# GpSimd's gathers tied to the slots that VectorE makes

## The chip, the cores and the metric

The program runs on one core of one Trainium2 chip. Its time is the device time of one execution in microseconds (us). Five engines are named below: TensorE (PE, with its weight loads as PEld), VectorE (DVE), ScalarE (ACT), GpSimd (POOL) and SyncE (SP), which issues most of the DMA transfers. Each engine works through its own list of instructions in order and waits on semaphores (counters) for the others.

## The reference, cut to what matters

```python
x: (12500, 64) float32;  src, dst: (400000,) int32, sorted by dst;  edge_attr_64: (400000, 64)
msg = x[src] + edge_attr_64
agg = segment_sum(msg, dst, 12500)
h = relu(agg @ W1 + b1)
out = layernorm(x + h @ W2 + b2)
```

Each edge takes the row of its source node, adds its own row of 64 numbers, and all edges of one destination are summed. A small two-layer network and a normalisation over the 64 columns follow.

## The kernel before, in words

The 400,000 edges are cut into 625 chunks of 640 (5 tiles of 128 edges). The sum over edges is a matrix product with a one-hot matrix of destinations, which VectorE makes by comparison (L876, `mark`). The edge rows of every chunk are loaded by SyncE (`gmsg`, `cmsg`) and go through TensorE this way (L1126, `products`). The node rows are treated in two ways.

**Counted chunks.** For the first 440 chunks no node row is fetched edge by edge. Instead the kernel counts how often each source node stands in each destination's list, and multiplies the counts by `x`, which stays on chip. The counting is cut into 622 **slots**. For a slot VectorE makes two one-hot matrices, `oh_lo` (L937) and `oh_key` (L941), in `make_slot`; the second adds one to the semaphore `slot_made`. TensorE multiplies them (L1144, `count_piece`), ScalarE copies the counts out (L725), and TensorE multiplies them by `x` (L1161, `multiply`). There are three buffers for a slot's matrices, so VectorE is at most three slots ahead of TensorE.

**Gathered chunks.** For the last 185 chunks GpSimd fetches the node rows: five gathers (indirect DMAs, L614, `gather`) a chunk, 925 in all, each 128 rows into `xmsg`. `xmsg` holds five chunks, so the first gather of a chunk waits until TensorE has used the chunk five before (semaphore `summed`, L609). At most three gathers are under way: a gather waits until the one three before it has landed (semaphores `landed`, `IN_FLIGHT = 3`, L612). TensorE's `products` wait for all five.

**Groups of slots.** Every 15 slots or so a new table of edges is needed. VectorE finds where it begins (L831, `run_at`), GpSimd loads it by another indirect DMA (L623, `records`, 42 of them), standing in the same list as the gathers, and VectorE turns it into `lows` and `keys` (L839, L841, `subtract`), for which it waits until the load has landed. This happens two slots after the load's place in GpSimd's list.

**What sets the order.** A planner, `timeline`, gives every slot a time and puts each gather at a slot: `GATHERS_AT[s]`. Slot 0 has 18 gathers, slots 1 to 7 have 12 together, and 616 slots have one or more, nearly always one or two. `JOBS_AT[s]` says at which slot TensorE uses a pair of chunks, two to six slots after the pair's last gather. These lists set only the order of the instructions inside each engine's list. Before the change GpSimd's loop over the slots has no wait on the slots: the next gather begins as soon as its `landed` and `summed` allow.

Of the kernel before, what the change touches and what calls it, by code (L numbers as in the profile page):

```python
# [122 lines left out]
def timeline(units, slots, groups, gathered, counted):  # L123

    cost = [x.n * (67 + 51 * x.width) + 290 for x in slots]
    S, total = len(slots), sum(cost)
    FIRST, LAST = 45.0, 20.0 + PACE * gathered
    begin, run = [], 0
    for c in cost:
        begin.append(FIRST + (LAST - FIRST) * run / total)  # L130
        run += c
    chunk = (LAST - 20.0) / gathered
    gathers_at = [[] for _ in range(S + 1)]
    s = 0
    for g in range(5 * gathered):
        while s < S and begin[s] < 20.0 + chunk * g / 5:
            s += 1
        gathers_at[s].append(divmod(g, 5))
    pairs = [(20.0 + chunk * (k + 2) + 5.0, "gather", k) for k in range(0, gathered - 1, 2)]
    pairs += [(42.0 + (LAST - 42.0) * (i + 1.) / counted, "count", i) for i in range(0, counted - 1, 2)]  # L140
    pairs.sort()
    jobs_at = [[] for _ in range(S + 1)]
    s = 0
    for q in range(0, len(pairs), 2):
        while s < S and begin[s] < pairs[min(q + 1, len(pairs) - 1)][0]:
            s += 1
        for k, (_, kind, i) in enumerate(pairs[q:q + 2], q):
            jobs_at[s] += [(2 * k, kind, i), (2 * k + 1, kind, i + 1)]
    kind, i = ("gather", gathered - 1) if gathered % 2 else ("count", counted - 1)
    jobs_at[S].append((2 * len(pairs), kind, i))  # L150
    return gathers_at, jobs_at


def build(nc, x, src, dst, edge_attr, w1, b1, w2, b2, out):
# [24 lines left out]
    def width_of(kind, i):  # L179
# [21 lines left out]
    REC = 3 * FINE  # L201
    RUN = P // FINE
    PAD = max(0, max(RANGES[r // P][1] + RUN * j + RUN for r, (_, _, j) in enumerate(WINDOWS)) - CFINE)
    assert PAD <= 5 * P
    DENSE = [u for u, x in enumerate(UNITS) if max(x.passes) * P > TOP]
    single = lambda g: len({(w, j) for _, w, j in WINDOWS[g * P:g * P + P]}) == 1 and all(
        n - m == w for (m, w, _), (n, _, _) in zip(WINDOWS[g * P:g * P + P], WINDOWS[g * P + 1:g * P + P]))
    LISTED = next(g for g in range(GROUPS) if all(single(k) for k in range(g, GROUPS)))
    LIST = LISTED * P
# [22 lines left out]
    GATHERS_AT, JOBS_AT = timeline(UNITS, SLOTS, GROUPS, GCH, CCH)  # L232
# [43 lines left out]
    with ExitStack() as ctx:  # L276
# [3 lines left out]
        def sem(name):  # L280
            return ctx.enter_context(nc.semaphore(name))
# [120 lines left out]
        slot_made, piece_used, iotas_set = sem("slot_made"), sem("piece_used"), sem("iotas_set")  # L402
# [171 lines left out]
        def _(pool):  # L574
# [31 lines left out]
            def gather(k, j):  # L606
                t = k % XSLOTS
                if j == 0 and k >= XSLOTS:
                    pool.wait_ge(summed, PLACE["gather", k - XSLOTS] + 1)  # L609
                q = k * TILES + j  # L610
                if q >= IN_FLIGHT:
                    pool.wait_ge(landed[q % IN_FLIGHT], 16 * (q // IN_FLIGHT))  # L612
                at, of = t * TILES + j, k * TILES + j
                pool.indirect_dma_start(xmsg[:, at * D:(at + 1) * D], None, x,  # L614
                                        bass.IndirectOffsetOnAxis(ap=idx_t[:, of:of + 1], axis=0)
                                        ).then_inc(landed[q % IN_FLIGHT], 16)

            def load_records(g):
                pool.wait_ge(run_ready, g + 1)
                pool.wait_ge(records_out, 48)  # L620
                if g >= 2:
                    pool.wait_ge(tables_turned, g - 1)
                pool.indirect_dma_start(records[g % 2][:, :], None, record_dram,  # L623
                                        bass.IndirectOffsetOnAxis(ap=run_at[g % 2][:, 0:1], axis=0)
                                        ).then_inc(records_in[g % 2], 16)

            pool.wait_ge(taken["idx"], NTURNS["idx"])
            for s in range(NS + 1):
                for g in SEARCH.get(s - 3, []):
                    load_records(g)  # L630
                for k, j in GATHERS_AT[s]:
                    gather(k, j)
                    if (k, j) == (2, 4):
                        for g in range(EARLY_GROUPS):
                            load_records(g)
# [647 lines left out]
```

## Time and profile before

| | us |
|---|---|
| median of 3 runs (lowest, highest) | 1440.9 (1431.23, 1441.21) |
| the profiled execution, its own time | 1444.28 |
| its span, first to last instruction | 1442.5 |
| busy: PE, DVE, POOL, ACT | 1218.0, 1212.9, 966.1, 738.9 |

The trace gives each instruction's start and length. "Idle before" is the time in which the engine had nothing running before an instruction, and what ended it. The chain of waits follows the end of the program back, at each step to what released it: a piece "DMA xmsg" there runs from the start of a gather to its landing, and "issue" is time in which the engine waited for nothing that the profile shows. A wait that an instruction carries itself has no row; a wait in a separate instruction has one, under the engine's sequencer (POOLq).

### The profile page before, as it was taken

Reading aid. Unit: us, or ns where it says so; the run is one execution under the profiler, and the core shown is the slowest. Engines: PE = TensorE matmul, PEld = TensorE weight load, DVE = VectorE, ACT = ScalarE, POOL = GpSimd, SP = SyncE. Lnnn points to the kernel's source line nnn. Section 1 sums busy time; section 2 is a strip of 40 time slices with the busy share of each in tenths; the row PEclk is TensorE's granted clock in tenths of the full one; section 3 lists DMA queues with packets and bytes.
Section 4 is the critical chain, followed back from the end, with each engine's and each line's share of the span. In section 5 each row is a group of like instructions: output and inputs, shape, how many; then the busy total and the mean of one; then the engine's idle time right before and its main releaser. Section 6 shows DMA issues by size and latency. Waiting matters only on the chain.

```text
span 1442.5 us, 46133 instructions
## 1 busy us (share of the span) xinstructions
PE 1218.0 (84%) x18752; PEld 1110.6 (77%) x18753; DVE 1212.9 (84%) x2701; ACT 738.9 (51%) x935; POOL 966.1 (67%) x1045
## 2 busy tenths in 40 slices
PE   1258778888898989889888989999999999999994
PEld 1157668787788878888888878888898888988863
DVE  5299988887899989989998978988898999898555
ACT  3644423233355555545545556666666666666342
POOL 5477777767777777777766677666667677666432
PEclk8556697888999998999998999999999999999997
DMA  6635444444444444444444434444434443444412
GB/s 170 144 82 137 117 112 125 115 116 106 132 107 120 117 129 106 120 114 107 124 108 106 124 95 112 108 117 111 105 102 124 105 122 103 106 107 116 94 45 60
DMA packets 150054, 161.06 MB, mean 112 GB/s; under 512 B 42291, under 2 KB 134035, under 8 KB 149507
## 3 DMA queue, kind: packets, MB, share of 16 engines
q1 hardware_dynamic: 118229, 123.61, 29.4%
q0 software_dynamic: 31616, 34.50, 13.0%
q8 instruction: 151, 2.47, 0.7%
q14 instruction: 58, 0.48, 0.1%
HBM read 153.06 MB, written 4.93 MB: 110 GB/s over the span
## 4 chain that ended last, share of the span: by engine, by line
PE 26%; DMA 23%; POOL 23%; issue 17%; DVE 8%; ACT 2%; DVEq 1%; POOLq 0%; SPq 0%; ACTq 0%
DMA xmsg<-in_x,idx_t 22%; POOL xmsg L614 21%; PE sums_ps L1161 12%; PE counted_ps L1144 7%; PE chunk_ps L1126 6%; DVE oh_key L941 2%; DVE oh_lo L937 2%; ACT counts L725 2%; POOL records L623 1%; DMA records<-edge_records,run_at 1%; DVE counts L950 1%; POOL x_parts L663 1%; DMA lists<-in_src 1%; DVEq L889 1%; DVE lists L906 1%
## 5 line engine op out<-in xcount | busy, mean ns | idle before, releaser
L614 POOL DMA_INDIRECT xmsg<-in_x,idx_t x925 | 886.5, 958 | 376.8 <-issue 229.2
L725 ACT CAST counts<-counted_ps 128x784 bf16<-128x784 f32 (+2 forms) x728 | 617.1, 865 | 475.7 <-PE counted_ps L1144 471.4
L1144 PE MATMUL counted_ps<-oh_key,oh_lo 128*128 128x98 bf16 (+1 forms) x5264 | 581.8, 233 | 130.6 <-DVE oh_key L941 89.4
L1161 PE MATMUL sums_ps<-x_parts,counts 128*128 128x193 bf16 (+3 forms) x4900 | 630.5, 254 | 0.6
L1144 PEld LDWEIGHTS counted_ps<-oh_key,oh_lo 128*128 128x128 bf16 x5264 | 384.1, 103 | 186.8 <-DVE oh_key L941 123.8
L937 DVE TENSOR_TENSOR oh_lo<-chunk_ps,tables 128x768 bf16<-128x768 f16 (+3 forms) x622 | 443.1, 712 | 57.4 <-PE counted_ps L1144 46.6
L1161 PEld LDWEIGHTS sums_ps<-x_parts,counts 128*128 128x128 bf16 (+3 forms) x4900 | 457.0, 118 | 5.3 <-issue 3.8
L941 DVE TENSOR_TENSOR oh_key<-chunk_ps,tables 128x1176 bf16<-128x1176 f16 (+2 forms) x622 | 458.2, 737 | 0.0
L1126 PE MATMUL chunk_ps<-onehot,cmsg 128*64 128x16 f32 (+4 forms) x4400 | 167.9, 222 | 5.7 <-DVE lists L906 3.9
L1126 PEld LDWEIGHTS chunk_ps<-onehot,cmsg 128*64 128x64 f32 x4400 | 154.0, 147 | 21.9 <-issue 8.5
L876 DVE TENSOR_TENSOR onehot<-chunk_ps,rel_t 128x480 f32<-128x480 f32 (+6 forms) x313 | 134.5, 471 | 4.9
L906 DVE TENSOR_TENSOR lists<-lists,chunk_ps 64x48 f32 (+6 forms) x625 | 113.6, 182 | 25.2 <-PE chunk_ps L1126 9.9
L700 ACT ACTIVATE tables<-turn_ps,zero 128x512 f16<-128x512 f32 x42 | 28.9, 687 | 129.3 <-PE turn_ps L1096 127.0
L1126 PE MATMUL chunk_ps<-onehot,gmsg 128*64 128x48 f32 (+3 forms) x1850 | 83.1, 243 | 6.9 <-DMA xmsg<-in_x,idx_t 3.5
L1126 PEld LDWEIGHTS chunk_ps<-onehot,gmsg 128*64 128x64 f32 x1850 | 73.0, 156 | 15.0 <-issue 11.1
L1126 PE MATMUL chunk_ps<-onehot,xmsg 128*64 128x48 f32 (+3 forms) x1850 | 81.0, 240 | 0.0
L1126 PEld LDWEIGHTS chunk_ps<-onehot,xmsg 128*64 128x64 f32 x1850 | 73.3, 156 | 0.0
L839 DVE COPY lows<-records 128x128 f16<-128x128 f16 x42 | 9.4, 224 | 71.2 <-DMA records<-edge_records,run_at 71.2
L623 POOL DMA_INDIRECT records<-edge_records,run_at x42 | 39.7, 945 | 31.4 <-DVE run_at L831 15.9
L663 POOL TENSOR_TENSOR x_parts<-x_parts,keys 128x512 f32<-128x512 f32 (+2 forms) x14 | 13.1, 935 | 37.4 <-DVE keys L1053 37.3
L826 DVE TENSOR_SCALAR_CACHE_REDUCE less_b<-most_b,node_t 128x846 bf16<-128x846 int16 (+41 forms) x42 | 34.9, 832 | 1.4 <-issue 1.4
L1095 PE MATMUL turn_ps<-ident,keys 128*128 128x128 f32 x42 | 15.5, 370 | 17.7 <-issue 14.8
(111 smaller groups left out, 444.8 us busy)
## 6 DMA issues: line engine op xcount, KB each, us to landing
cmsg<-in_edge_attr SPq DMA_DIRECT2D x440, 160.0 KB
gmsg<-in_edge_attr SPq DMA_DIRECT2D x185, 160.0 KB
xmsg<-in_x,idx_t POOLq DMA_INDIRECT x925
out_nodes<-x_parts SPq DMA_DIRECT2D x11, 256.0 KB, 2.6
edge_records<-counts SPq DMA_DIRECT2D x1, 1500.0 KB
lists<-in_src SPq DMA_DIRECT2D x1, 1400.0 KB
lists<-in_dst SPq DMA_DIRECT2D x1, 1400.0 KB
records<-edge_records,run_at POOLq DMA_INDIRECT x42
```

Of the source, the lines that this page charges most:

```text
L614: pool.indirect_dma_start(xmsg[:, at * D:(at + 1) * D], None, x, bass.IndirectOffsetOnAxis(ap=idx_t[:, of:of + 1], axis=0)).then_inc(lande ...
L623: pool.indirect_dma_start(records[g % 2][:, :], None, record_dram, bass.IndirectOffsetOnAxis(ap=run_at[g % 2][:, 0:1], axis=0)).then_inc(r ...
L700: nc.scalar.activation(tables[g % TABLES][:, :, :], turn_ps[:, 0:2 * P].unsqueeze(2).broadcast_to([P, 2 * P, 2]), ACT.Relu, bias=zero[:, 0 ...
L725: nc.scalar.copy(to.rearrange("p h (m n) -> p h m n", m=m), ps.rearrange("p m (n h) -> p h m n", h=HI)).then_inc(unit_kept, 1)
L826: nc.vector.tensor_scalar(less_b[:, 0:b - a], most_b[g % 2][:, 0:b - a], node_t[:, g:g + 1], 0.0, ALU.is_lt, ALU.add, accum_out=found[g % ...
L876: nc.vector.tensor_tensor(onehot[place // 2 % OSLOTS][:, 0:n * w].rearrange("p (j n) -> p j n", j=n), node_ps[:, 0:w].unsqueeze(1).broadca ...
L906: nc.vector.tensor_tensor(to, to, pair_ps[place // 2 % 2][place % 2 * D:(place % 2 + 1) * D, 0:w], ALU.add).then_inc(added, 1)
L937: nc.vector.tensor_tensor(oh_lo[s % RING][:, 0:n * P].rearrange("p (k n o) -> p k n o", k=n, o=2), lo_ps.rearrange("p (n o) -> p n o", o=2 ...
L941: nc.vector.tensor_tensor(oh_key[s % RING][:, 0:n * w].rearrange("p (k n o) -> p k n o", k=n, o=2), key_ps[:, 0:w].rearrange("p (n o) -> p ...
L1126: mm = nc.tensor.matmul(pair_ps[place // 2 % 2][half * D:(half + 1) * D, 0:w], of[:, j * D:(j + 1) * D], onehot[place // 2 % OSLOTS][:, (h ...
L1144: mm = nc.tensor.matmul(unit_ps[u][:, col:col + slot.key_cols], oh_lo[s % RING][:, n * P:(n + 1) * P], oh_key[s % RING][:, n * slot.key_co ...
L1161: mm = nc.tensor.matmul(sums_ps[0:n, 0:XC], counts[b % 2][:, h * P:h * P + n], x_parts[:, h * XC:(h + 1) * XC], start=(h == 0), stop=(h == ...
```

## The change

Before the gathers of a slot `s`, GpSimd waits until VectorE has made the slot before it: `slot_made >= s` counts the slots 0 to s-1. Slot 0 has no such wait, and neither has a slot without gathers. Loads of `records` stand ahead of the wait of their slot.

```diff
             for s in range(NS + 1):
                 for g in SEARCH.get(s - 3, []):
                     load_records(g)
+                if s and GATHERS_AT[s]:
+                    pool.wait_ge(slot_made, s)
                 for k, j in GATHERS_AT[s]:
                     gather(k, j)
                     if (k, j) == (2, 4):
```

The limit of three gathers under way is in the kernel before as well and is unchanged. No instruction changes its place; the waits do. In the lists below the names behind "waits" stand in the order of the compiled program: where there are several, the last is carried by the gather itself and those ahead of it stand in one separate wait instruction in front of the gather.

GpSimd's list near the start, at slots 2 to 5; before:

```order
L614 DMA xmsg<-in_x,idx_t 128x64 [waits landed2]
L614 DMA xmsg<-in_x,idx_t 128x64 [waits landed0]
L614 DMA xmsg<-in_x,idx_t 128x64 [waits landed1]
L614 DMA xmsg<-in_x,idx_t 128x64 [waits landed2]
L614 DMA xmsg<-in_x,idx_t 128x64 [waits landed0]
L614 DMA xmsg<-in_x,idx_t 128x64 [waits landed1,summed]
L614 DMA xmsg<-in_x,idx_t 128x64 [waits landed2]
```

and now:

```order
L614 DMA xmsg<-in_x,idx_t 128x64 [waits landed2,slot_made]
L614 DMA xmsg<-in_x,idx_t 128x64 [waits landed0]
L614 DMA xmsg<-in_x,idx_t 128x64 [waits landed1,slot_made]
L614 DMA xmsg<-in_x,idx_t 128x64 [waits landed2]
L614 DMA xmsg<-in_x,idx_t 128x64 [waits landed0,slot_made]
L614 DMA xmsg<-in_x,idx_t 128x64 [waits landed1,summed,slot_made]
L614 DMA xmsg<-in_x,idx_t 128x64 [waits landed2]
```

The first gather of a slot now carries the wait for the slot itself, and its wait for a landing has moved into a separate instruction ahead of it.

GpSimd's list around a load of `records` (`tables_turned` and `run_ready` are what that load waits for); before:

```order
L614 DMA xmsg<-in_x,idx_t 128x64 [waits landed1,summed]
L614 DMA xmsg<-in_x,idx_t 128x64 [waits landed2]
L614 DMA xmsg<-in_x,idx_t 128x64 [waits landed0]
L614 DMA xmsg<-in_x,idx_t 128x64 [waits landed1]
L614 DMA xmsg<-in_x,idx_t 128x64 [waits landed2]
L623 DMA records<-edge_records,run_at 128x384 [waits tables_turned,records_out,run_ready]
L614 DMA xmsg<-in_x,idx_t 128x64 [waits landed0,summed]
L614 DMA xmsg<-in_x,idx_t 128x64 [waits landed1]
```

and now:

```order
L614 DMA xmsg<-in_x,idx_t 128x64 [waits landed1,summed]
L614 DMA xmsg<-in_x,idx_t 128x64 [waits landed2,slot_made]
L614 DMA xmsg<-in_x,idx_t 128x64 [waits landed0,slot_made]
L614 DMA xmsg<-in_x,idx_t 128x64 [waits landed1,slot_made]
L614 DMA xmsg<-in_x,idx_t 128x64 [waits landed2]
L623 DMA records<-edge_records,run_at 128x384 [waits tables_turned,records_out,run_ready]
L614 DMA xmsg<-in_x,idx_t 128x64 [waits landed0,summed,slot_made]
L614 DMA xmsg<-in_x,idx_t 128x64 [waits landed1]
```

The load keeps its place and its waits, and stands behind gathers that now wait for slots. Over the whole list, 742 gathers carried their wait for a landing themselves before and 180 had it in a separate instruction; now 245 carry it and 677 have it separate, so 497 have changed over. Where `summed` already implies the slot, no wait for the slot is left (62 gathers).

## Rows read from the trace of the kernel before

**Rows 1.** The page: the span.

```profile
span 1442.5 us, 46133 instructions
```

**Rows 2.** Two stretches: us, busy (count) of each engine, PEclk, DMA share, GB/s.

```profile
135.00:845.00 710.00, 617.55 (x10302) 571.74 (x10301) 630.12 (x1387) 322.74 (x398) 505.65 (x537) 0.89 0.44 116
845.00:1345.00 500.00, 471.32 (x7111) 433.36 (x7109) 444.33 (x1058) 321.55 (x431) 345.15 (x367) 0.99 0.42 108
```

**Rows 3.** The chain of waits by line, of 135 to 845 us, then of 845 to 1345.

```profile
by line: DMA xmsg<-in_x,idx_t 33.1%; POOL xmsg L614 32.1%; issue 20.8%; PE sums_ps L1161 3.0%; POOL records L623 1.9%; PE counted_ps L1144 1.9%; PE chunk_ps L1126 1.7%; DVE oh_key L941 1.4%; DMA records<-edge_records,run_at 1.4%; DVE oh_lo 
...
by line: PE sums_ps L1161 26.3%; PE counted_ps L1144 15.4%; PE chunk_ps L1126 13.3%; POOL xmsg L614 12.2%; DMA xmsg<-in_x,idx_t 10.2%; issue 10.1%; ACT counts L725 4.4%; DVE oh_key L941 1.9%; PE turn_ps L1172 0.8%; POOL records L623 0.8%; D
```

**Rows 4.** L839 up to 850 us, its idle time before (us, times), then from 850 on.

```profile
L839 DVE COPY lows<-records x30: 130/195/426, 65.6 to 846.9; 128x128 f16<-128x128 f16 x30
...
  DMA records<-edge_records,run_at: 71.2, 23
...
L839 DVE COPY lows<-records x12: 173/184/347, 891.4 to 1333.0; 128x128 f16<-128x128 f16 x12
```

**Rows 5.** TensorE's products of gathered chunks: busy, mean ns, idle before them.

```profile
L1126 PE MATMUL chunk_ps<-onehot,gmsg 128*64 128x48 f32 (+3 forms) x1850 | 83.1, 243 | 6.9 <-DMA xmsg<-in_x,idx_t 3.5
```

**Rows 6.** The gathers, 135 to 845 us: min/median/max ns; idle before them, us, times.

```profile
L614 POOL DMA_INDIRECT xmsg<-in_x,idx_t x511: 938/944/997, 134.2 to 843.1; - x171
...
  DMA xmsg<-in_x,idx_t: 65.9, 105
```

**Rows 7.** The same of 845 to 1345 us.

```profile
L614 POOL DMA_INDIRECT xmsg<-in_x,idx_t x354: 938/944/977, 845.6 to 1344.4; - x177
...
  DMA xmsg<-in_x,idx_t: 39.7, 64
```

**Rows 8.** The chain at 255 us (start, us, what): a landing awaited in a separate instruction.

```profile
255.69 3.75 DMA xmsg<-in_x,idx_t
...
259.46 0.02 POOLq L612
259.48 0.72 issue
260.20 0.94 POOL xmsg L614
```

**Rows 9.** The chain at 308 us: a landing that the gather itself awaits.

```profile
308.10 4.15 DMA xmsg<-in_x,idx_t
312.26 0.26 issue
```

**Rows 10.** The chain at 504 us: a separate wait that is met already.

```profile
504.30 0.94 POOL xmsg L614
...
505.50 0.02 POOLq L612
505.52 0.03 issue
505.55 0.94 POOL xmsg L614
```

**Rows 11.** The separate waits of the gathers, the whole span.

```profile
L612 POOLq EVENT_SEMAPHORE  x180: 17/17/17, 78.2 to 1338.9; - x180
```

**Rows 12.** Gathers begun by 88.5 us; slots made by 88.5 and by 98.4 us.

```profile
L614 POOL DMA_INDIRECT xmsg<-in_x,idx_t x30 | 37.6, 1253 | 35.8 <-DMA xmsg<-in_x,idx_t 19.9 <-ACT idx_t L686 9.6 <-issue 6.4
L941 DVE TENSOR_TENSOR oh_key<-chunk_ps,tables 128x1176 bf16<-128x1176 f16 x6 | 4.5, 757 | 0.0
L941 DVE TENSOR_TENSOR oh_key<-chunk_ps,tables 128x1176 bf16<-128x1176 f16 x8 | 6.1, 756 | 0.0
```

**Rows 13.** Gathers begun by 979.2 us; slots made by 988.0 us.

```profile
L614 POOL DMA_INDIRECT xmsg<-in_x,idx_t x668 | 644.0, 964 | 277.1 <-issue 165.0 <-DMA xmsg<-in_x,idx_t 96.7 <-ACT idx_t L686 9.6
L941 DVE TENSOR_TENSOR oh_key<-chunk_ps,tables 128x1176 bf16<-128x1176 f16 (+2 forms) x422 | 310.6, 736 | 0.0
```

**Rows 14.** In order of time at 914 us: a load of records, and its reader.

```profile
914.41 0.94 POOL L623 DMA_INDIRECT records<-edge_records,run_at  x1 [2.44 <-DVE run_at L831]
...
922.66 0.27 DVE L839 COPY lows<-records 128x128 f16<-128x128 f16 x1
```

**Rows 15.** The chain at 844 us: such a load, from its start to its landing.

```profile
844.33 2.56 DMA records<-edge_records,run_at
```

## The prediction, as it was put on record before the result was known

> **What bounds the kernel now.** I read the page first (span 1442.5 us [rows 1]), then the table by stretches, the chain of waits of each stretch, the gathers' own waits, and the chain piece by piece. The reader is to see that there are two kernels in time, one bound by GpSimd's gathers and one not.
>
> From 135 to 845 us neither TensorE nor VectorE is full: 617.55 and 630.12 us busy of 710 [rows 2]. The chain of waits there lies on gathers: their landings 33.1%, their own time 32.1%, and most of the 20.8% "issue" between them [rows 3]. GpSimd's list leaves no room: 511 gathers of 0.944 us [rows 6], each behind a pause of 0.30 us (rows 8 and 9 show the special cases; 1.25 from start to start is the ordinary one [rows 10]), make 636 us. The 26 loads of records in the stretch (537 instructions less 511 gathers [rows 2, 6]) at 1.25 us are 32 us. Waiting for landings took 65.9 us in 105 cases [rows 6], of which 105 x 0.30 is the ordinary pause, so 34 us more. The sum is 702 of 710 us. What the end feels of this is mainly not TensorE waiting for gathers, which is only 3.5 us in all [rows 5], but VectorE waiting for records, loaded from the same list: 71.2 us in 23 cases, all of them before 850 us [rows 4].
>
> From 845 to 1345 us TensorE is 471.32 of 500 us busy [rows 2], the chain is mostly TensorE's [rows 3], and VectorE never waits for records [rows 4]. GpSimd's list is 354 gathers at 1.244, 13 loads at 1.25, and 39.7 - 64 x 0.30 = 20.5 us of landings [rows 2, 7]: 477 of 500 us, 23 us of room. There it runs ahead of the slots.
>
> **The change part by part.** The added line moves no instruction. It adds a condition, and it changes how another is waited for.
>
> *Term 1, the start.* 18 gathers stand at slot 0 and 12 at slots 1 to 7, so the 31st stands at slot 8. By 88.5 us 30 are begun, but 6 slots made, and the eighth is there only by 98.4 [rows 12]. The 31st begins up to 9.8 us later than it could now. Queued behind it are all gathers and the first loads of records. Until 134.2 us, 30 more gathers begin (925 less 511 and 354 is 60 [rows 6, 7]), 1.52 us apart, against 1.25 at the least, so 30 x 0.27 = 8 us could be made up, but landings take part of that. What is left at 135 us passes on, since GpSimd is full from there. Between 0 and 9.8 I take **+5 us**.
>
> *Term 2, the wait that moves, 135 to 845 us.* Up to here the slots are mostly ahead of the gathers (GpSimd is what is late), so the new wait itself should be met when it is reached. But a gather carries one wait itself, and 497 of the 922 gathers that wait for a landing (54%) now carry the slot and have the landing in a separate instruction; such instructions go from 180 [rows 11] to 677. The trace prices both forms. Where a gather itself awaits the landing, it begins 0.26 us after it (308.10 + 4.15 = 312.26, then 0.26) [rows 9]. Where a separate instruction does, it begins 0.76 us after it (255.69 + 3.75 = 259.44, next gather at 260.20) [rows 8]. A separate wait that is met already costs nothing: from 504.30 to 505.55 is 1.25 us [rows 10]. So each late landing in the separate form costs 0.50 us more. Of the 105 late ones [rows 6], 54% are 57, and 57 x 0.50 = **+28 us**. Landings that now come 0.26 to 0.76 us before the gather cost a part too, while of two late ones close together the second is partly covered; I let these stand against each other. The lower end is 0, if the delays run into waits that exist anyway. Cover: VectorE's slots are late next, since its records come 28 us later by the end of the stretch.
>
> The rows' 0.50 us can be set against a rule. The Trainium skill, page "DMA: Bandwidth & Descriptors", section "Anatomy of one DMA — SWDGE (gpsimd) path", puts the sequencer's dispatch at about 50 ns; as an estimate from that page, term 2 would be a tenth of what the rows give. The page "Perfetto Trace Analysis", section "DMA Instruction — SWDGE (GPSIMD)", has a gather decoded first and then waiting in a queue for its semaphores; by that, a wait in an instruction ahead holds the decoding back too, and the trace agrees with that direction.
>
> *Term 3, 845 to 1345 us.* Here the new wait does hold GpSimd: the 669th gather stands at slot 422 and began at 979.3 us, with 422 slots made only by 988.0 [rows 13]: 8.7 us later, the largest case there. The gathers can bear it, as TensorE uses a pair of chunks two to six slots after its last gather (mostly three to five), and a slot takes about 2.1 us (414 slots from 98.4 to 988.0 [rows 12, 13]). The records bear less: a load at 914.41 is read at 922.66 [rows 14] and takes about 2.56 us to land [rows 15], so 5.7 us are spare, and a delay of 5 or so fits while 8.7 does not. VectorE's lead of up to three slots covers part of what is left. The separate waits cost 64 x 0.54 x 0.50 = 17 us of GpSimd's time [rows 7], within its 23 us of room. I take **+5 us**, between 0 (all fits) and 17 (none does, since work can't be done ahead any more).
>
> After 1345 us there are no gathers and nothing changes.
>
> Sum: 5 + 28 + 5 = 38 us. The profiled execution took 1444.3 us, so 1482.3. It lies 3.4 us over the median of the runs shown, so I forecast 1479. With the ends of the terms, 0 to 9.8, 0 to 28 and 0 to 17, the sum goes from 0 to 55: 1441 to 1496.
>
> **The rivals.**
>
> *Nothing passes on.* The price of the separate wait is real on GpSimd but ends in other waits, and only the lost lead counts: 5 + 5, so 1451. For it: TensorE hardly ever waits for a gather [rows 5]. Against: 702 of 710 us [rows 2, 6] leave the list nowhere to lose time. Chance 0.15.
>
> *The change does nothing.* Where slots are ahead, the wait is met; where gathers are ahead, they had time; landings are early enough: 1441, by 3 either way. For it: separate waits that are met are free [rows 10]. Against: 105 late landings [rows 6]. Chance 0.10.
>
> *Not slower: spacing helps the landings.* One or two gathers a slot with a pause between could mean fewer of them under way beside the edge loads, and so faster landings: pieces of 3.75 and 4.15 us [rows 8, 9] stand against 2.56 for a load of records [rows 15]. The place is 135 to 845 us. A late landing costs 34/105 = 0.33 us beyond the pause now and 0.33 + 0.27 = 0.60 after, so it breaks even when the late ones fall from 105 to 57; at 30 it gains 34 - 18 = 16 us, less term 1: 1430. Against: GpSimd is late there, so the new wait should not space anything. Chance 0.07.
>
> *Worse: the second stretch becomes bound by gathers too*, terms 1 and 3 at their upper ends: 1496, and beyond if records come late in most of the 13 groups. Chance 0.08.
>
> **How the numbers follow.** My forecast has 0.60, with its own range of 1462 to 1490. The range of 8 in 10, 1446 to 1496, leaves out the kernel unchanged, the one not slower, and a little above. One per cent, 14 us, is about what a measurement can tell from no change: 1426 and 1455 are the borders. Faster: half of the rival that is not slower, 0.03. Within: the rest of it, the change that does nothing, and two thirds of the one where nothing passes on, 0.24. Slower: 0.73.
>
> **What would show it.** Term 2: 677 separate waits on L612; in the chain, pieces of 0.72 "issue" behind them far more often; GpSimd's waiting for landings well over 65.9 us in a stretch that has become some 28 us longer at the same work; VectorE waiting for records more than 71.2 us. Term 1: 30 gathers begun by about 98 us rather than 88.5. Term 3: waits of gathers for L941 after 850 us, and some waits of L839 there, where there were none. I am wrong if the late landings become fewer, or if the first stretch is as long as before with all those separate waits in it.

## The result, and the profile after

The changed kernel takes 1481.15 us (median of 10 runs, 1472.14 to 1489.17), the kernel before 1440.55 in the same sets of runs. The ratio is 1.0287, 95% interval 1.0259 to 1.0315: 2.9% or 41 us slower. The forecast was 1479. A cost or a gain in microseconds is, here and below, the ratio's share of the kernel before in the same set of runs; the plain difference of two medians can lie up to 3 us beside it.

The profiled execution is a short one of its kind (1474.89 us) and the one of before a long one (1444.28), so the two traces lie 31 us apart and not 41, and what the traces show is told in those 31.

The page of the changed kernel: the span; the chain by engine; the gathers, TensorE's products of gathered chunks, and VectorE's `lows` (busy, mean ns, idle before, what ended it). The two added lines move L839 to L841 and so on.

```profile
span 1473.1 us, 46630 instructions
...
PE 33%; DMA 23%; DVE 18%; issue 14%; POOL 8%; ACT 3%; DVEq 1%; POOLq 0%; SPq 0%; ACTq 0%
...
L614 POOL DMA_INDIRECT xmsg<-in_x,idx_t x925 | 887.3, 959 | 430.8 <-issue 182.4
...
L1128 PE MATMUL chunk_ps<-onehot,gmsg 128*64 128x48 f32 (+3 forms) x1850 | 83.1, 243 | 12.3 <-DMA xmsg<-in_x,idx_t 9.2
L841 DVE COPY lows<-records 128x128 f16<-128x128 f16 x42 | 9.7, 232 | 101.3 <-DMA records<-edge_records,run_at 101.1
```

The same line of the gathers before:

```profile
L614 POOL DMA_INDIRECT xmsg<-in_x,idx_t x925 | 886.5, 958 | 376.8 <-issue 229.2
```

The gathers themselves take as long as before; what grew is the idle time in front of them, from 376.8 us to 430.8. VectorE's waiting for records grew from 71.2 us [rows 4] to 101.1, which is 30 us, nearly the whole difference of the traces. TensorE's waiting for gathers, 3.5 us before [rows 5], is still only 9.2.

Where VectorE waits for them: L841 up to 870 us, and from there on (before, [rows 4]).

```profile
L841 DVE COPY lows<-records x29: 129/195/445, 66.0 to 828.9; 128x128 f16<-128x128 f16 x29
...
  DMA records<-edge_records,run_at: 84.4, 24
...
L841 DVE COPY lows<-records x13: 195/195/407, 873.1 to 1363.3; 128x128 f16<-128x128 f16 x13
...
  DMA records<-edge_records,run_at: 16.6, 11
```

Before, no load read after 850 us came late; now 11 of 13 do, by 1.5 us each. (The first of the 13 is the counterpart of the last early one before, read at 846.9.)

The table by stretches, as in [rows 2]: in 710 us TensorE gets 21 us less of its work done, VectorE 22 us less; in the later 500 us both do what they did.

```profile
135.00:845.00 710.00, 596.56 (x9875) 554.34 (x9873) 608.05 (x1335) 304.94 (x378) 493.04 (x523) 0.88 0.43 111
845.00:1345.00 500.00, 469.82 (x7159) 431.91 (x7156) 444.09 (x1055) 320.21 (x428) 338.51 (x359) 1.00 0.42 110
```

So most of the time goes in the first stretch. The ends of some of VectorE's slots, taken from the two traces, say the same:

| slots made | before, us | after, us | later by |
|---|---|---|---|
| 26 | 135.6 | 137.1 | 1.5 |
| 51 | 190.6 | 197.4 | 6.9 |
| 151 | 395.1 | 407.9 | 12.8 |
| 251 | 626.8 | 645.6 | 18.8 |
| 351 | 853.6 | 879.9 | 26.2 |
| 451 | 1039.2 | 1062.1 | 22.9 |
| 551 | 1221.8 | 1250.6 | 28.8 |
| 622 | 1352.9 | 1381.9 | 29.0 |

By slot 351 the changed kernel is 26.2 us late, and between slots 451 and 551 it loses another 6.

The separate wait instructions of the gathers, the 30 gathers begun by 98.4 us (by 88.5 before, [rows 12]), and the chain at 628 us, where a landing is awaited in a separate instruction:

```profile
L612 POOLq EVENT_SEMAPHORE  x677: 17/17/43, 68.4 to 1380.4; - x170
```

```profile
L614 POOL DMA_INDIRECT xmsg<-in_x,idx_t x30 | 43.2, 1439 | 39.9 <-DMA xmsg<-in_x,idx_t 18.7 <-ACT idx_t L688 10.2 <-issue 6.1
```

```profile
628.63 3.60 DMA xmsg<-in_x,idx_t
632.23 0.02 issue
632.25 0.02 POOLq L612
632.27 0.72 issue
632.99 3.61 DMA xmsg<-in_x,idx_t
```

The gather at 632.99 begins 0.76 us after the landing at 632.23, the price of the separate form in [rows 8]. In the trace 615 gathers carry the wait for a slot, one for each slot after slot 0 that has gathers. So no such wait was left out of the compiled program: the 62 gathers named ahead of the prediction wait for `summed` without being the first of their slot, and had none.

What ended the gathers' idle time between 135 and 845 us (us, times):

```profile
L614 POOL DMA_INDIRECT xmsg<-in_x,idx_t x497: 938/944/990, 134.6 to 843.1; - x166
...
  DMA xmsg<-in_x,idx_t: 67.9, 137
  DVE oh_key L943: 35.5, 55
```

This view has to be read with care. A gather that waits for a landing and a slot is put down to the update that came last before it, whatever value it waits for. Counted from the events in the trace, only 12 of the 500 gathers from the 76th to the 575th begin right after the slot that they wait for (0.20 to 0.35 us behind it, or 0.70 to 0.85). The landings, counted the same way over the 61st to the 571st gather: before, 57 gathers began 0.25 to 0.30 us after a landing that they carried, and 24 began 0.75 to 0.80 us after one awaited ahead of them; now 17 and 86.

### The profile page after: what moved, and what is told of

It reads as the page before. It is cut to its first block, busy times and chain, and to the rows that moved or that the text cites. A ratio compares the mean times of both kernels' runs of the same rounds, so it can differ in the third digit from the quotient of the medians.

```text
span 1473.1 us, 46630 instructions
## 1 busy us (share of the span) xinstructions
PE 1223.6 (83%) x18752; PEld 1117.7 (76%) x18753; DVE 1214.5 (82%) x2701; ACT 738.7 (50%) x935; POOL 966.9 (66%) x1045
## 4 chain that ended last, share of the span: by engine, by line
PE 33%; DMA 23%; DVE 18%; issue 14%; POOL 8%; ACT 3%; DVEq 1%; POOLq 0%; SPq 0%; ACTq 0%
DMA xmsg<-in_x,idx_t 16%; PE sums_ps L1163 14%; PE counted_ps L1146 9%; PE chunk_ps L1128 8%; POOL xmsg L614 7%; DVE oh_key L943 7%; DVE oh_lo L939 6%; DMA records<-edge_records,run_at 6%; ACT counts L727 2%; DVE onehot L878 2%; DVE lists L908 1%; DVEq L891 1%; DVE counts L952 1%; POOL x_parts L665 1%; DMA lists<-in_src 1%
## 5 line engine op out<-in xcount | busy, mean ns | idle before, releaser
L614 POOL DMA_INDIRECT xmsg<-in_x,idx_t x925 | 887.3, 959 | 430.8 <-issue 182.4
L1128 PE MATMUL chunk_ps<-onehot,cmsg 128*64 128x16 f32 (+4 forms) x4400 | 171.0, 224 | 5.8 <-DVE lists L908 4.2
L1128 PEld LDWEIGHTS chunk_ps<-onehot,cmsg 128*64 128x64 f32 x4400 | 157.0, 150 | 22.3 <-issue 9.5
L841 DVE COPY lows<-records 128x128 f16<-128x128 f16 x42 | 9.7, 232 | 101.3 <-DMA records<-edge_records,run_at 101.1
```

The lines of the kernel that those rows point to most:

```text
L1128: mm = nc.tensor.matmul(pair_ps[place // 2 % 2][half * D:(half + 1) * D, 0:w], of[:, j * D:(j + 1) * D], onehot[place // 2 % OSLOTS][:, (h ...
```

## The experiments

Two theories stood against each other. **W**: the form of the landing wait costs most. **H**: holding GpSimd back to the slots costs the time. All runs of one set ran on one chip beside the kernel before; ratios are to that.

**The slot wait in the separate instruction.** The gather carries its landing wait as before:

```diff
                 if q >= IN_FLIGHT:
                     pool.wait_ge(landed[q % IN_FLIGHT], 16 * (q // IN_FLIGHT))
+                if slot:
+                    pool.wait_ge(slot_made, slot)
...
-                for k, j in GATHERS_AT[s]:
-                    gather(k, j)
+                for n, (k, j) in enumerate(GATHERS_AT[s]):
+                    gather(k, j, s if n == 0 else 0)
```

> The same waits for the slots as the change, but each gather keeps the form in which it waited for its landing before (742 carry it themselves), and the wait for the slot stands in the separate instruction. Theory W (the form of the landing wait costs most): the 0.50 us falls away from the late landings and is paid only where the slot itself is late; 10 to 22 us over the kernel before instead of 40. Rival H (holding GpSimd back to the slots costs the time, in whatever form): as the change, 35 to 45 us over.

Measured: 1453.07 us against 1431.25, ratio 1.0158 (1.0130 to 1.0186), 23 us. The same conditions in another form cost little more than half of the change's 41 us. H alone falls, but this lies just above the 10 to 22 that W gave, and well above the 10 us that the prediction gave the holding. A slot that comes late is paid at the dearer price here: such a gather begins 0.76 to 0.79 us after its slot, and in the changed kernel, where it carries the wait for the slot, 0.26.

**Landing waits separate, nothing held.**

```diff
+                if s > 6 and GATHERS_AT[s]:
+                    pool.wait_ge(slot_made, s - 6)
```

> GpSimd waits for the slot seven before (slot_made >= s - 6), which is always made by then, so nothing is held; but 492 more gathers have their landing wait in a separate instruction. Theory W: 20 to 28 us over the kernel before, all of it gained before slot 350. Rival H: no difference.

Measured: 1457.91 against 1431.25, ratio 1.0190 (1.0161 to 1.0220), 27 us, within what W gave. Its gathers, its `lows`, and one of the reasons given for the gathers' idle time (us, times, longest):

```profile
L614 POOL DMA_INDIRECT xmsg<-in_x,idx_t x925 | 886.0, 958 | 400.0 <-issue 170.2 <-DMA xmsg<-in_x,idx_t 163.6 <-DVE oh_key L943 47.8
```

```profile
L841 DVE COPY lows<-records 128x128 f16<-128x128 f16 x42 | 9.0, 214 | 83.5 <-DMA records<-edge_records,run_at 83.4
```

```profile
POOL xmsg L614 <- DVE oh_key L943: 47.8, 101, 2.7
```

The idle time before the gathers rises without any holding (376.8 us before). This execution and the traced one of before come from different sets of runs. Their traces lie only 12 us apart, and so do their waits for records (83.4 and 71.2). The last row cannot be true as it stands: this kernel awaits a slot seven back. It shows that "<-DVE oh_key" in the profile after is largely a landing wait under another name.

**The first slots alone, the late slots alone, the middle alone.** Each is the first experiment with the slot wait at some slots only:

```diff
-                    gather(k, j, s if n == 0 else 0)
+                    gather(k, j, s if n == 0 and s < 25 else 0)
```

> The wait for the slot only at slots 1 to 24, with the landing waits as in the kernel before. Term 1 alone: 5 to 10 us over the kernel before, all of it by slot 50 and kept from there. Rival: the lead at the start is worth nothing, within 2 us.

> The wait for the slot only from slot 348 on, with the landing waits as in the kernel before. Term 3 without the separate landing waits: 0 to 7 us over the kernel before, after slot 450. Rival: the second stretch loses all its lead and becomes bound by gathers, 15 us or more.

> The wait for the slot only at slots 25 to 347, with the landing waits as in the kernel before. The prediction took nothing for the holding in this stretch, because gathers are late against the slots there: 0 to 3 us over the kernel before. If the holding bites there too, 5 to 10 us, which with the first and the late slots would make up the 22 us of the run with the slot waits separate.

Measured: the first slots 1438.31 against 1431.25, ratio 1.0053 (1.0037 to 1.0069), 7.6 us; the late ones (`s >= 348`) 1438.76, ratio 1.0042 (1.0018 to 1.0065), 6 us; the middle (`25 <= s < 348`) 1451.72 against 1440.81, ratio 1.0094 (1.0077 to 1.0111), 13.5 us. The lead at the start is worth something, and the late stretch does not become bound by gathers. The middle was dearer than either expectation.

Where the time goes can be read from four traces of one chip, by the ends of VectorE's slots. Up to slot 347 the run that holds the late slots alone is the kernel before in all its waits, so the others can be set against it. The run with separate landing waits is not later than it at slot 51, and 24.6 us later at slot 351. The run that holds the first slots is 5.4 us later at slot 51 and 7.0 at slot 351; from slot 25 on its waits are those of the kernel before. Against it, the run that holds the late slots loses 4.6 us between slots 451 and 551. These are the places that were expected. They are single executions, so a few microseconds of each may be chance.

The middle: with the slot wait separate at all slots, the trace is 11.0 us later at slot 351 than with the first slots alone. Of the 500 gathers from the 76th to the 575th, 15 begin right after their slot there, and waited 9.8 us together beyond the ordinary pause of 0.30 us, of which 15 x 0.50 = 7.5 us is the price of the form. In the trace of the middle alone there are 11 such gathers with 5.3 us, and it is 4.5 us later than the kernel before at slot 351. That trace is of the shortest of its executions, 1444.53 us, so it can't show the other 8 of the 13.5 us.

**The change without the holding in the middle.**

```diff
-                    pool.wait_ge(slot_made, s)
+                    pool.wait_ge(slot_made, s - 6 if 25 <= s < 348 else s)
```

> The change, but at slots 25 to 347 GpSimd waits for the slot seven before (always made), so that the landing waits stay separate there and nothing is held. If the holding in the middle, 13 us alone, and the separate landing waits cover each other, this is as slow as the change, 37 to 43 us over the kernel before. If they add up, it is 25 to 31 us over.

Measured: 1472.25 against 1435.33, ratio 1.0276 (1.0238 to 1.0313), 40 us. That is the change's ratio within both intervals. Next to the separate landing waits the holding in the middle adds nothing that can be told from the 41 us, where the intervals leave some 5 us open.

**Landings carried always.** The kernel before, with `summed` awaited behind the landing, so that it is the one in the separate instruction:

```diff
-                if j == 0 and k >= XSLOTS:
-                    pool.wait_ge(summed, PLACE["gather", k - XSLOTS] + 1)
                 q = k * TILES + j
                 if q >= IN_FLIGHT:
                     pool.wait_ge(landed[q % IN_FLIGHT], 16 * (q // IN_FLIGHT))
+                if j == 0 and k >= XSLOTS:
+                    pool.wait_ge(summed, PLACE["gather", k - XSLOTS] + 1)
```

> The kernel before, but where a gather waits for a landing and for TensorE (summed) as well, it carries the landing and has summed in the separate instruction: none of 922 landings is awaited in a separate instruction, before it was 180. Theory W: 4 to 9 us under the kernel before, gained before slot 350 (40 late landings of this form in all, some 20 in the first stretch, 0.50 us each). Rival: the form matters only by chance, no difference.

Measured: 1425.53 against 1438.24, ratio 0.9909 (0.9886 to 0.9933), 13 us faster. The direction is W's, the size is more than expected. The idle time before the gathers falls from 376.8 us in the kernel before to 353.2:

```profile
L614 POOL DMA_INDIRECT xmsg<-in_x,idx_t x925 | 887.2, 959 | 353.2 <-issue 241.1 <-DMA xmsg<-in_x,idx_t 95.2 <-ACT idx_t L686 9.8
```

**Four under way**, in the kernel before, in the change, and with the separate landing waits that hold nothing:

```diff
-IN_FLIGHT = 3
+IN_FLIGHT = 4
```

> The kernel before with IN_FLIGHT = 4. Theory W: landings are late only because three gathers of 1.25 us (3.75 us) are hardly longer than a landing takes; with four nearly none is late, the waits for landings in the first stretch (34 us beyond the pauses) go, and the kernel is 20 to 37 us under the kernel before. Rival: four under way land slower, since the bytes and the edge loads are the same, and nothing is gained.

> The change with IN_FLIGHT = 4. Theory W: no landing is late, so the separate form costs nothing; only the holding is left, 12 to 22 us over the run with four under way and without the change, and so under the kernel before. Rival H (the holding costs all): 35 to 45 us over the run with four under way.

> The landing waits in the separate form, nothing held (slot_made >= s - 6), and four gathers under way. Theory W: the form costs only where landings are late; with four they are not, so the 26 us that it cost with three shrink to 0 to 4 us over the run with four under way (30 to 35 under the kernel before). Rival: the separate instruction costs time of its own at each of 492 gathers, 20 us or more over the run with four.

Measured: four alone 1404.42 against 1438.24, ratio 0.9766 (0.9745 to 0.9788), 34 us faster; with the change 1424.08, ratio 0.9895 (0.9874 to 0.9916), so 19 us over four alone; with separate landing waits 1406.23 against 1440.81, ratio 0.9773 (0.9752 to 0.9794), 1 us over four alone. All three lie within what W gave. The gathers with four, and with four and the separate form:

```profile
L614 POOL DMA_INDIRECT xmsg<-in_x,idx_t x925 | 887.0, 959 | 313.5 <-issue 251.1 <-DMA xmsg<-in_x,idx_t 44.8 <-ACT idx_t L686 10.0
```

```profile
L614 POOL DMA_INDIRECT xmsg<-in_x,idx_t x925 | 888.7, 961 | 315.4 <-issue 177.1 <-DMA xmsg<-in_x,idx_t 83.9 <-DVE oh_key L943 38.7
```

The same 672 separate instructions that cost 27 us with three under way cost about 1 us with four: 313.5 and 315.4 us of idle time before the gathers. A separate wait that is met already is free, as in [rows 10]; it costs where the landing that it awaits is late. Among the 61st to the 571st gather 85 begin 0.75 to 0.80 us after such a landing with three under way, and 16 with four. GpSimd also has more room with four: it idles 50.8 us before its loads of records, against 31.4 in the kernel before, so that part of a delay may be hidden there.

**Four or five under way and landings carried.** The reordering above, with `IN_FLIGHT` 4 and 5:

> Four under way and every landing carried by the gather. Theory W: the same as four under way alone, within 3 us, because hardly any landing is late with four. If landings are still late with four, it is some us faster than that.

> Five under way and every landing carried. If landings are hardly ever late with four, as theory W has it, the fifth gives little: 0 to 6 us under the run with four under way (34 to 43 under the kernel before). If depth itself is what helps (rival), a gain of the size of the fourth's again.

Measured: four 1400.82 against 1438.24, ratio 0.9739 (0.9719 to 0.9758); five 1403.25 against 1440.81, ratio 0.9740 (0.9715 to 0.9764). Both are some 37.5 us faster than the kernel before, and the best versions found. Against four alone the reordering gives 4 us, with intervals that overlap. The fifth gains nothing more, though hardly a landing is awaited any longer (with five; us, times, longest):

```profile
POOL xmsg L614 <- issue: 273.7, 897, 0.3
POOL xmsg L614 <- ACT idx_t L686: 8.9, 1, 8.9
POOL xmsg L614 <- DMA xmsg<-in_x,idx_t: 8.6, 2, 5.1
```

## Why the prediction was right, and where it was not

**The sum.** The run without the holding in the middle has the three terms and nothing else: 40 us. The prediction's 5 + 28 + 5 make 38, and the parts measured alone 7.6 + 27 + 6 = 40.6.

**Term 1, the start: 5 us taken, 7.6 measured alone.** The 30th gather has begun by 98.4 us, as foretold, and at the 51st slot VectorE is 6.9 us late. The 5 was a value taken within 0 to 9.8.

**Term 2, the wait that moves: 28 us taken, 27 measured alone.** The mechanism is the one named, and so is the price: 0.76 us after the landing in the chain, and nothing where the landing is early. The count came out partly by chance. 57 late landings of 105 were to change over to the separate form; by the trace 62 more begin late in that form (24, now 86), but only 40 fewer in the carried one (57, now 17). In all, 22 more are late than before. The prediction had named such landings and set them against others that are covered. The Trainium skill's page "Perfetto Trace Analysis", section "DMA Instruction — SWDGE (GPSIMD)", has the gather decoded before its own wait; the runs agree that a wait ahead of it (0.76 us) costs more than the wait it carries (0.26). The dispatch of about 50 ns that the page "DMA: Bandwidth & Descriptors", section "Anatomy of one DMA — SWDGE (gpsimd) path", gives is far from this 0.50 us difference, and the measurement decides. What the 0.50 us consist of, no run here shows.

**Term 3, the late slots: 5 us taken, 6 measured alone.** The mechanism is the one named: records come late by a little, 16.6 us in 11 cases, and of that little reaches the end: from slot 351 to slot 622 the lateness grows from 26.2 us to 29.0. That VectorE's lead hides the rest is likely, but no run separates it. The 5 was taken within 0 to 17, so that it is so near is luck. The run alone has not quite the same holding either: it pays the separate form for its slots, and the change for its landings.

**The step that did not hold in full** is within term 2: that from 135 to 845 us the new wait is met when it is reached. In the changed kernel 12 of 500 gathers there begin right after their slot. Alone, the holding in the middle costs 13.5 us. In the change it costs nothing that can be measured, which is what the sum took. The four parts alone make 7.6 + 27 + 13.5 + 6 = 54 us; without the price of the form in the middle, 11 x 0.50 us by its trace, some 49; and the change took 41. So the holding in the middle and the separate landing waits cover each other in part, by 8 to 13 us, where the intervals of the parts are 2 to 4 us each. How they do it no run shows, and it was not foreseen.

**A sign that failed** is "waiting for landings well over 65.9 us": the row says 67.9, because waits for several conditions are named after the last update, and "DVE oh_key" took a share of 35.5. The signs that held are the 677 separate waits, the first stretch 26 us longer at the same work (slot 351), the 71.2 us that became 101.1, and the waits for records after 850 us. Neither sign of being wrong came: the late landings did not become fewer (81 before, 103 now, in both forms), and the first stretch is longer.

**The rivals.** "The change does nothing" fell with the result. "Nothing passes on" fell with the landing waits alone costing 27 us. "Spacing helps the landings" fell: a landing took 3.00 us on average before (gathers 61 to 571, from start to the last of its semaphore events) and 2.95 after, and more of them are late. The second stretch did not become bound by gathers: TensorE is 469.82 of 500 us busy there.

**Open:** how the holding in the middle and the separate landing waits cover each other, 8 of the 13.5 us that the holding in the middle costs alone, and 10 of the 41 us. No trace shows the last two, and single executions of one kernel differ by more than that.

## What to carry to other kernels

Where an instruction has several waits, look in the compiled list which one it carries and which stand in an instruction ahead of it; the one that comes late belongs in the instruction, and those that are met early can stand ahead for nothing. Before an engine's list is tied to another engine, sum up the list by stretches: where it fills the stretch, as 702 of 710 us here by the prediction's sum, small delays on it can become time of the whole. And when a wait for a transfer shows up often and short, try one more transfer under way first; here that was worth 34 us, nearly as much as the change cost.

## What the runs showed of the hardware that was not expected

More gathers under way did not make a gather slower: from start to landing it took 3.00, 3.02 and 3.00 us on average with three, four and five (gathers 61 to 571). The start after a landing is sharply in two classes: of the 922 gathers that await one before the change, none begins less than 0.258 us after a landing that it carries, and none less than 0.759 us after one awaited ahead of it.
